# A transformer block on one core: routing weights spread by DMA instead of by TensorE, down products two pairs later

### What does this kernel compute?

```python
logits = x @ classifier_weight.T                       # 40 experts
scores = softmax(logits)
_, topk_idx = top_k(scores + e_score_correction_bias, 6)
w_full = zeros((T, 40)).at[arange(T)[:, None], topk_idx].add(take_along_axis(scores, topk_idx, 1) * 2.5)
out = x * w_full[:, 32:].sum(-1, keepdims=True)        # the zero experts
for e in range(32):                                    # gate_up: 2*64 x 128, down: 128 x 64
    gate, up = split(x @ gate_up[e].T, 2)
    out = out + w_full[:, e, None] * (silu(gate) * up @ down[e].T)
x = x + gb * out
```

### What was edited?

The transposed weights of a tile stay fp32. They are written to a scratch tensor in DRAM (33 x 512 numbers), and the sync engine's DMA queue reads them back with a partition stride of zero: for each group of four pairs, two transfers of 512 KB that fill 64 partitions each, and one of 256 KB for the zero experts. The second VectorE product reads them in SBUF. The weights go into four tiles that other stages no longer need, plus one of their own. The routing work of the next tile moves to pairs 4 to 9, its transposes to pair 10 of the tile before; the second product lags two pairs behind the first (`LEAD`), the down product five pairs behind the up product. The gated tile has four buffers instead of two. On GpSimd, building the selection matrices is gone, and the small steps of the next tiles' layer norm are at other pairs. The core of the diff:

```diff
+        GROUP = 4
+        LEAD = 2
+        LAG = 3 + LEAD
+        gated_own = sb("gated_own", [P, 2, 512])
+        route_own = sb("route_own", [P, GROUP, 512])
+        route_w = (x_all[:, 4:8, :, :].rearrange("p b j d -> p b (j d)"),
+                   rows_room[:, 0:GROUP * 512].rearrange("p (k n) -> p k n", k=GROUP),
+                   scan_in[:, :, :].rearrange("p w (k n) -> p (w k) n", n=512),
+                   route_own[:, :, :])
+        zero_rep = rows_room[:, GROUP * 512:(GROUP + 1) * 512]
+        gated = (gated_own[:, 0, :], gated_own[:, 1, :], rows_room[:, (GROUP + 1) * 512:(GROUP + 2) * 512],
+                 raw_u[:, 1536:2048])
+        weight_t = wmod_sb[0:E_R + 1, 0:512]
...
+            def spread_weights(n, par):
+                sp.wait_ge(weight_t_done, n + 1)
+                sp.dma_start(kept_w[par], weight_t).then_inc(weight_kept, 16)
+                sp.wait_ge(weight_kept, (n + 1) * 16)
+                for g in range(PAIRS // GROUP):
+                    wait(sp, act_done, (n - 1) * PAIRS + GROUP * (g + 1))
+                    for e2 in range(2):
+                        one = kept_w[par, GROUP * 2 * g:GROUP * 2 * (g + 1), :].rearrange("(k e2) n -> e2 k n", e2=2)[e2]
+                        sp.dma_start(route_w[g][e2 * INNER:(e2 + 1) * INNER, :, :],
+                                     one.unsqueeze(0).broadcast_to([INNER, GROUP, 512])).then_inc(in_route[g], 16)
+                    if g == 0:
+                        wait(sp, zero_done, n)
+                        sp.dma_start(zero_rep, kept_w[par, E_R:E_R + 1, :].broadcast_to([P, 512])).then_inc(in_zero, 16)
+            spread_weights(0, 0)
+            spread_weights(1, 1)
+            with sp.Fori(0, (B - 2) // 2) as i:
+                leave(i * 2)
+                spread_weights(i * 2 + 2, 0)
+                leave(i * 2 + 1)
+                spread_weights(i * 2 + 3, 1)
+            leave(B - 2)
+            leave(B - 1)
...
             def prepare_weights(n):
                 act.wait_ge(weight_mm, n + 1)
-                wait(act, route_mm, n * PAIRS)
-                wait(act, zero_mm, n)
-                a.activation(w3t[:, :], bank[0:W_ROWS, PREP_B, :].bitcast(BF16)[:, 0:512], ACT.Identity).then_inc(weight_t_done, 1)
+                wait(act, weight_kept, n * 16)
+                a.activation(weight_t, bank[0:E_R + 1, FT_B, :], ACT.Identity).then_inc(weight_t_done, 1)
...
+            def prepare_zero(n):
                 after(n)
...
+                v.tensor_copy(weight[:, :, E_R], zero_w[:, :]).then_inc(weight_done, 1)
...
+            def take_up(q, p):
+                dve.wait_ge(silu_done, q + 1)
+                dve.wait_ge(up_mm, q + 1)
+                v.tensor_tensor(gated[p % 4], silu_g[:, p % 2, :], bank[:, UP_B[p % 2], :], ALU.mult).then_inc(gated_done, 1)
+            def weigh(q, p, c):
+                dve.wait_ge(gated_done, q + 1)
+                if p % GROUP == 0:
+                    dve.wait_ge(in_route[p // GROUP], (c + 1) * 32)
+                wait(dve, lo_done, q - 3)
+                v.tensor_tensor(act4[:, p % 4, :], gated[p % 4], route_w[p // GROUP][:, p % GROUP, :], ALU.mult).then_inc(act_done, 1)
             def experts(c, par, has_prev, has_next, has_two):
                 for p in range(PAIRS):
                     q = c * PAIRS + p
-                    if has_prev and p == 3:
+                    if has_prev and p == LAG:
                         leave_down(c - 1, 1 - par)
-                    dve.wait_ge(silu_done, q + 1)
-                    dve.wait_ge(up_mm, q + 1)
-                    wait(dve, act_done, q - 1)
-                    v.tensor_tensor(gated[:, p % 2, :], silu_g[:, p % 2, :], bank[:, UP_B[p % 2], :], ALU.mult).then_inc(gated_done, 1)
-                    if has_prev and has_next and p == 0:
-                        prepare_stats(c + 1)
-                    if has_next and p == 1:
-                        prepare_moments(c + 1)
-                    if has_two and p == 2:
-                        prepare_v(c + 2)
-                    if has_next and p == 8:
+                    take_up(q, p)
+                    if has_next and p == 4:
                         at[0] = 0
                         prepare_shift(c + 1)
-                    if has_next and p == 10:
+                    if has_two and p == 5:
+                        prepare_v(c + 2)
+                    if has_next and p == 7:
+                        prepare_top(c + 1)
+                    if has_next and p == 8:
+                        prepare_chosen(c + 1)
+                    if has_next and p == 9:
+                        prepare_zero(c + 1)
+                    if has_two and p == 10:
+                        prepare_moments(c + 2)
+                    if p >= LEAD:
+                        weigh(q - LEAD, p - LEAD, c)
+                    elif has_prev:
+                        weigh(q - LEAD, PAIRS + p - LEAD, c - 1)
+                    if p == 3:
+                        zero_experts(c, par)
+                    if has_next and p == 6:
                         prepare_sum(c + 1)
-                    if has_next and p == 11:
-                        prepare_top(c + 1)
-                    if has_next and p == 12:
-                        prepare_chosen(c + 1)
-                    if has_next and p == 13:
-                        prepare_part1(c + 1)
-                    if p == 14:
-                        zero_experts(c, par)
-                    dve.wait_ge(gated_done, q + 1)
-                    dve.wait_ge(route_mm, q + 1)
-                    wait(dve, lo_done, q - 3)
-                    v.tensor_tensor(act4[:, p % 4, :], gated[:, p % 2, :], bank[:, ROUTE_B[p % 2], :], ALU.mult).then_inc(act_done, 1)
-                    if has_next and p == 10:
                         prepare_scores(c + 1)
-                    if has_prev and p == 10:
+                    if has_next and p == 7:
+                        prepare_mark(c + 1)
+                    if has_next and p == 8:
+                        prepare_weights(c + 1)
+                    if has_two and p == 9:
+                        prepare_stats(c + 2)
+                    if has_prev and p == 8:
                         finish(c - 1)
-                    if has_next and p == 11:
-                        prepare_mark(c + 1)
-                    if has_next and p == 12:
-                        prepare_weights(c + 1)
-                    if has_next and p == 13:
-                        prepare_part2(c + 1)
-                        prepare_part3(c + 1)
...
+                for j in range(NT):
+                    done = mm(bank[0:E_R + 1, FT_B, j * P:(j + 1) * P], weight[:, j, 0:E_R + 1], ident[:, 0:P], start=True, stop=True)
                 done.then_inc(weight_mm, 1)
...
                     q = c * PAIRS + p
                     if p == 0:
                         pe.wait_ge(h2_lo_done, c + 1)
-                    if p != (1 if has_prev else 2):
-                        gate_product(c, par, p)
+                    gate_product(c, par, p)
                     wait(pe, gated_done, q - 1)
                     split_product(bank[:, UP_B[p % 2], :], 1, p, h2_hi[:, par, :], h2_lo[:, par, :]).then_inc(up_mm, 1)
-                    if has_next and p == 7:
+                    if not has_prev and p == 2:
+                        prepare_weights(0)
+                    if p >= LAG:
+                        down_product(c, p - LAG)
+                    elif has_prev:
+                        down_product(c - 1, PAIRS - LAG + p)
+                    if has_next and p == 0:
+                        prepare_zt(c + 1)
+                    if has_next and p == 3:
                         prepare_logits(c + 1, 1 - par)
-                    if p == 1 and not has_prev:
-                        gate_product(c, par, 2)
-                        keep_warm(bank[:, ROUTE_B[0], :], 8)
-                    if p == (0 if has_prev else 1):
-                        prepare_weights(c)
-                        if has_prev:
-                            down_product(c - 1, PAIRS - LAG)
-                            gate_product(c, par, 1)
-                        pe.wait_ge(weight_t_done, c + 1)
-                        if not has_prev:
-                            route(c, 0)
-                    if p or has_prev:
-                        route(c, p)
-                    if p == LAG + 1:
-                        down_product(c, 0)
-                    if p > LAG:
-                        down_product(c, p - LAG)
-                    elif has_prev and 0 < p < LAG:
-                        down_product(c - 1, PAIRS - LAG + p)
-                    if has_next and p == 4:
-                        prepare_zt(c + 1, has_two)
-                    if has_prev and p == 9:
-                        transpose_down(c - 1, has_next)
-                    if p == 12:
-                        zero_product(c)
-                    if has_two and p == 1:
```

(153 more changed lines are left out.)

13 lines of the change are left out of this document (removed).

### What did one profiled run look like?

How to read it: one execution, slowest core, us unless ns; L and a number is a source line. 1 busy time by engine, 2 the same in 40 slices (tenths; PEclk the granted TensorE clock), 3 DMA queues, 4 the chain that set the end, 5 groups by cost and what they waited for, 6 DMA issues and landing times. The chain is left out here.

```text
span 443.0 us, 6980 instructions
## 1 busy us (share of the span) xinstructions
PE 410.9 (93%) x1929; PEld 296.1 (67%) x1929; DVE 317.9 (72%) x823; ACT 246.3 (56%) x464; POOL 253.0 (57%) x280
## 2 busy tenths in 40 slices
PE   8476589999999999999999999999999999999995
PEld 5332267766677677777776777777677767767773
DVE  5988866436757975786597669857975995597654
ACT  4798235335556465556644673656475456736441
POOL 5678897003474585458545943774485557447542
PEclk9789769999999999999999999999999999999999
DMA  8890000000000000000000000000000000000000
GB/s 228 142 156 0 0 1 1 0 1 1 1 1 1 0 2 1 24 3 0 1 24 2 1 0 24 1 0 24 1 1 0 24 2 1 1 24 2 1 25 24
DMA packets 14825, 8.25 MB, mean 19 GB/s; under 512 B 1157, under 2 KB 14664, under 8 KB 14792
## 3 DMA queue, kind: packets, MB, share of 16 engines
q1 hardware_dynamic: 14776, 7.87, 8.0%
q10 hardware_dynamic: 16, 0.00, 0.0%
HBM read 5.77 MB, written 2.10 MB: 18 GB/s over the span
## 5 line engine op out<-in xcount | busy, mean ns | idle before, releaser
L480 POOL TENSOR_TENSOR act_lo<-gu_raw,act_hi 128x512 fp32r<-128x512 f32 x127 | 164.0, 1294 | 136.4 <-ACT act_hi L630 136.3
L994 DVE TENSOR_TENSOR gated<-gu_raw,bank 128x512 f32<-128x512 f32 x128 | 87.6, 685 | 75.3 <-ACT gu_raw L639 37.9
L630 ACT ACTIVATE act_hi<-gu_raw 128x512 fp32r<-128x512 f32 x128 | 80.3, 627 | 73.0 <-DVE gu_raw L1018 73.0
L639 ACT ACTIVATE gu_raw<-bank 128x512 f32<-128x512 f32 x128 | 75.7, 591 | 62.7 <-PE bank L1262 62.6
L1260 PE MATMUL bank<-h_hi,w_hi 128*128 128x512 f32 x256 | 107.3, 419 | 0.1
L1261 PE MATMUL bank<-h_lo,w_hi 128*128 128x512 f32 x256 | 101.1, 395 | 0.0
L1262 PE MATMUL bank<-h_hi,w_lo 128*128 128x512 f32 x256 | 100.9, 394 | 0.0
L1018 DVE TENSOR_TENSOR gu_raw<-gated,bank 128x512 f32<-128x512 f32 x128 | 87.1, 681 | 5.5 <-PE bank L1267 3.5
L1260 PE MATMUL bank<-act_hi,w_hi 128*128 128x512 f32 x128 | 71.7, 560 | 0.5 <-POOL act_lo L480 0.5
L1260 PEld LDWEIGHTS bank<-h_hi,w_hi 128*128 128x128 f32 x256 | 48.6, 190 | 10.6 <-POOL h_lo L472 0.6
L1262 PEld LDWEIGHTS bank<-h_hi,w_lo 128*128 128x128 f32 x256 | 48.2, 188 | 11.1
(11 more groups left out here) (174 smaller groups left out, 548.2 us busy)
## 6 DMA issues: line engine op xcount, KB each, us to landing
x_all<-in_L_attn_x_dram SPq DMA_DIRECT2D x4, 512.0 KB, 6.7
gu_raw<-_L_ffn_gate_up_proj_dram SPq DMA_DIRECT2D x4, 512.0 KB, 9.5
out_dram<-dn_raw SPq DMA_DIRECT2D x8, 256.0 KB, 2.3
wmod_sb<-in_L_wmod_dram SPq DMA_DIRECT2D x1, 384.0 KB, 3.1
wg_sb<-in_L_attn_w_gate_dram SPq DMA_DIRECT2D x1, 64.0 KB
cls_sb<-n_classifier_weight_dram SPq DMA_DIRECT2D x1, 20.0 KB
route_bias_sb<-ore_correction_bias_dram SPq DMA_DIRECT2D x1, 20.0 KB
c_row<-in_L_c_dram ACTq DMA_DIRECT2D x1, 4.0 KB
```

The lines of the kernel that those rows point to most:

```text
L480: g.tensor_tensor(act_lo[:, p % 4, :], act4[:, p % 4, :], act_hi[:, p % 4, :].bitcast(F32), ALU.subtract).then_inc(lo_done, 1)
L630: a.activation(act_hi[:, slot, :], act4[:, slot, :], ACT.Identity).then_inc(hi_done, 1)
L639: a.activation(silu_g[:, p % 2, :], bank[:, GATE_B[p % 2], :], ACT.Silu).then_inc(silu_done, 1)
L994: v.tensor_tensor(gated[:, p % 2, :], silu_g[:, p % 2, :], bank[:, UP_B[p % 2], :], ALU.mult).then_inc(gated_done, 1)
```

### How fast was the old version?

| | before |
|---|---|
| time, median of 3 runs (lowest to highest) | 446.16 us (443.46 to 446.57) |
| the profiled execution: time, span | 444.74 us, 443.0 us |
| busy over the span: PE, DVE, ACT, POOL | 93%, 72%, 56%, 57% |
| busy in 240 to 280 us: PE, DVE, ACT, POOL | 39.39, 30.96, 23.90, 24.56 of 40 us |
| granted TensorE clock, span; 145 to 443 us | 0.973; 1.00 |
| PE waits for the second VectorE product (L1018), in all | 3.4 us in 9 waits |
| DMA moved | 8.25 MB, most of it in the first tenth of the span |

### What did the forecast say?

The prediction took TensorE to bound the expert stage: 446.2 us - 31.6 (products removed) + 4 (fp32 transposes) + 3 (VectorE's stops of TensorE) + 4 (first tile's stall) = 425.6 us. It predicted 426 us, range 418 to 438 us.

### Did it help?

Change in run time: +23.6%.

The changed kernel takes 549.72 us (median of 4 runs, 549.59 to 549.99) against 444.81 us (443.38 to 446.57, 4 runs) of the kernel before on the same chip: 1.236 times as long, interval 1.230 to 1.242, or 105 us slower. Forecast were 426 us.

A forecast was written before the change was run, and what follows sets the result against it.

The forecast's parts named there:

- TensorE bounds it: Expert stage, from about 108 us on: TensorE sets the pace, 39.4 of 40 us busy in 240 to 280 us.
- VectorE 80% busy: Expert stage at the new pace: VectorE, with 30.96 us of work in 40 us before, is near 80% busy.
- 3 us allowed for all its stops of TensorE: Expert stage: VectorE's clusters of routing work may stop TensorE now and then, 3 us in all.
- VectorE's second product reads two SBUF tiles; such a product takes 692 against 681 ns, so nothing is gained: VectorE's second product in the expert stage: reading two SBUF tiles takes 692 ns against 681 ns, no gain.
- The saving on TensorE: Expert stage: 128 routing products go, 29.7 us at 0.232 us each, and eight for zero experts, 1.9 us; together 31.6 us.
- the forecast sum: Whole kernel: 446.2 - 31.6 (products removed) + 4 (transposes) + 3 (VectorE's stops) + 4 (first tile) = 425.6 us.
- The transposes of the weights: TensorE, each tile: fp32 transposes take 1.06 us instead of 0.43, plus 4 us over the tiles, at most 5.
- The bandwidth of the broadcasts: DMA, each tile: 4.25 MB at 222 GB/s take 19 us of the tile's 34; only the first tile should see it.
- The strongest case for slower: Broadcasts: 512 KB transfers of 6.7 us do not overlap, 57 us a tile, about 564 us in all; slower given 0.09.
- The first tile: First tile: weights go to DRAM and back before the first down product, 4 us more stall than before allowed.

### Why was the prediction wrong?

The prediction was 426 us, 20 us faster, and its range ended at 438 us; measured were 549.7 us, 105 us slower. The main cause is an order of instructions that the prediction did not read. The change let the second VectorE product lag two pairs behind the first, and ScalarE's high part lag two pairs behind its silu as well. As both engines work in order, silu, first product, second product and high part became a ring, each waiting for the one before it, of 2.70 us a pair, against 2.10 us of work for TensorE. With ScalarE's high part moved one pair later, and nothing else, the kernel took 475.3 us instead of 549.7; with VectorE's two products swapped, 472.2 us; and the kernel before, given the same order, went from 443.7 to 516.0 us.

Step by step:

- "TensorE bounds it" was true of the kernel before, and it was carried over to the kernel after without a look at the other engines' order. Busy time said that they would fit (VectorE 80% busy, with 3 us allowed for all its stops of TensorE), but a ring is not seen in busy time: it is the sum of latencies around it. A tile's other work on ScalarE lies in the ring too, such as two loads of function tables of 1.28 us, and so does what VectorE does between its two products, so the tile of 370 to 423 us takes 52.6 us where 16 pairs of 2.70 us are 43. This is the step that failed, and it cost about 74 us.
- The lag of two and the four gated tiles give TensorE slack. They give none between ScalarE and VectorE, whose lags are equal, as long as VectorE's second product stands behind its first; with the two swapped and the lags left equal, 77 us came back.
- "VectorE's second product reads two SBUF tiles; such a product takes 692 against 681 ns, so nothing is gained" took its price from the first 40 us of the kernel, where GpSimd had only small operations (128x4) beside it. In the expert stage it meets GpSimd's 1.28 us subtraction in each pair. With the high part one pair later, and so the ring open, the second products took 1.00 us in the mean (127.9 us for 128, the sum of their groups) instead of 0.68, VectorE was busy for 35.3 us of a tile of 42.0 us, and the kernel was still 30 us slower than before. With GpSimd's subtractions cut to 8 columns from the second tile on as well it took 446.9 us. This is the second miss, 28 us, of which some 4 us lie at the end of the last tile, where TensorE waits for the subtractions themselves. The Trainium skill, page "SBUF — State Buffer", section "SBUF: two separate sides", says that VectorE and GpSimd share a port pair that is locked for a whole instruction, also by a VectorE operation with two SBUF inputs against a GpSimd operation that reads SBUF. The trace agrees: a product that started 0.04 us after a subtraction took 1.80 us and ended 0.56 us after it. In the kernel before each product had one input in PSUM, and all 128 second ones took 652 to 690 ns, beside subtractions or not.
- The saving on TensorE was right in the pair. With the high part later, the subtractions cut to 8 columns and each broadcast cut to one partition, undisturbed pairs follow in 2.10 us instead of 2.32. In the tile the output stores are then 38.6 us apart instead of 41.0 (mean of four tiles in the middle), 2.4 us saved where the forecast sum came to 3.1. The transposes of the weights cost 1.06 us a tile as forecast, which over the 0.43 of before makes 5 us in eight tiles and not the 4 of the sum, and TensorE still waits for the weights from VectorE before them, 6.9 us in 6 tiles.
- The bandwidth of the broadcasts was right: 44.07 MB in 38.0% of 16 engines' 548.3 us is 212 GB/s against the 222 forecast. The strongest case for slower, serial transfers with 564 us, did not happen: VectorE waited for a broadcast only in the first tile. That its time was close to the one measured is chance: with most of the bytes taken away (one partition filled instead of 64) the kernel stayed at 543.3 us. The traffic still costs 5 to 6 us that were not forecast, as a gap of VectorE at the turn of its loop.
- The first tile was mis-sized, 4 us for what came to some 13 us. The weights leave for DRAM at 119.2 us and VectorE goes on at 128.5, TensorE at 130.4 after 7.1 us of idling, and then at the lower clock for a while. The timeline of the changed kernel:

```profile
119.18 0.30 SPq L381 DMA_DIRECT2D kept_w<-wmod_sb  x1
...
128.50 0.69 DVE L1013 TENSOR_TENSOR gu_raw<-gated_own,x_all 128x512 f32<-128x512 f32 x1 [9.68 <-DMA x_all<-kept_w]
...
130.39 0.80 PE L1270 MATMUL bank<-h_hi,w_hi 128*128 128x512 f32 x1 [7.10 <-ACT gu_raw L658]
...
130.99 0.63 PE L1271 MATMUL bank<-h_lo,w_hi 128*128 128x512 f32 x1
```

  Two more parts: the expert stage begins at 110.6 us instead of 108.4, and the first silu stands behind the scaling of the second tile's norm (1.65 us) and a table load. The 13 us are an estimate from the kernel with high part, subtractions and broadcasts all changed. Its second tile's first silu is at 164.2 us against 153.3 before, 10.9 us later, where a tile should have saved 2.4. The last tile with what follows it saved only 0.5 us (43.0 against 43.5), some 2 us short: from its last silu to the end it was 10.7 us against 9.7.

The sum, from 549.7 us down: 74 us ring, 28 us GpSimd's subtractions, most of it through VectorE's products, and 6 us traffic, which gives 441 us. The 15 us from there to the 426 forecast are an estimate: the first tile, some 9 us over the 4 allowed, the end of the last tile, some 2, and the smaller saving in a tile for the rest. The 74 and the 28 us depend on the order in which they are taken out: inside the ring the held-up product (0.85 instead of 0.68 us) already made up 0.17 of the 2.70 us.

### What carries over to other kernels?

Before a lag is changed, write down for each pair of engines which instruction stands in front of which, and follow the waits round: a lag helps if the consumer's lag is greater than the producer's, or if the producer's instruction stands ahead of the one that would hold it up (the two edits gave back 74 and 77 us). If one goes round and comes back within one iteration, the sum of the latencies is the pace, however small each engine's busy share. And when an operand moves from PSUM to SBUF, price the instruction from rows where GpSimd runs beside it. Where there are none, an upper bound is to add the time of GpSimd's instruction to it (here 0.68 and 1.28 us; measured were up to 1.81 and 1.00 in the mean).

### What did the runs show of the hardware?

- A VectorE product of two SBUF tiles, 128 x 512 fp32, takes 0.68 us alone and up to 1.81 us against a GpSimd subtraction of 1.28 us; the profile shows the wait as a longer instruction and not as idle time, so a share of "busy" can be waiting. It goes both ways: GpSimd's subtractions took 1294 ns in the mean before and 1401 ns with the ring open.
- At the turn of its loop VectorE stood still for 7.4 to 8.4 us with 512 KB broadcasts under way in the four kernels with full traffic, for 2.2 and 2.5 us in the two with one-partition transfers and the later high part, and for 2.56 us in the kernel before. In each of these seven traces the gap ends 1.8 to 2.0 us after the end of a packet of the queue that loads instructions (q14); in the trace with the high part later, that packet ended at 255.14 us and VectorE went on at 257.13. So VectorE probably waited for its instructions. That the broadcasts made them late would fit, and no run shows it.
- TensorE's granted clock fell after idle stretches: 1.00 over the tile of 265 to 306 us before, 0.94 over that of 370 to 423 us after, and TensorE's products took 0.63 us instead of 0.40 after the 7.1 us of idling. The ring does not need the lower clock: in 523 to 531 us, with pairs of 2.70 us, it was 1.00. How much of the 74 us the clock adds was not measured.
